# Graph convolutions on one core: larger dense and gathered units, two PSUM banks, and a wait of Pool for each step's gathers

**Trace summary.** One profiled execution on the slowest core, in us unless ns is written; L12 is line 12 of the kernel. 1 busy time (PEld: TensorE's weight loads), 2 busy tenths in 40 slices (PEclk: granted clock), 3 DMA queues, 4 the chain that ended last, 5 costly groups with the idle time before them and its releaser, 6 DMA issues.

```text
span 9187.3 us, 158945 instructions
## 1 busy us (share of the span) xinstructions
PE 7676.3 (84%) x40104; PEld 5150.7 (56%) x40104; DVE 5133.5 (56%) x17514; ACT 2954.4 (32%) x6502; POOL 6720.8 (73%) x6696
## 2 busy tenths in 40 slices
PE   5578888888888888887599999999968999999996
PEld 4344444444444444444366666666655666666664
DVE  6678888888888888887523333332232333333323
ACT  4456666666666666665200000000000000000000
POOL 4777777777777777775477777777747777777774
PEclk8789999999999999998699999999978999999997
DMA  5347777777777777775378888888766888788876
GB/s 173 91 140 223 221 221 220 220 222 219 221 220 222 222 222 216 222 223 173 126 261 278 276 282 277 276 280 275 271 209 221 278 280 278 272 279 282 276 269 222
DMA packets 1329032, 2149.87 MB, mean 234 GB/s; under 512 B 306427, under 2 KB 1079948, under 8 KB 1328700
## 3 DMA queue, kind: packets, MB, share of 16 engines
q10 hardware_dynamic: 142400, 986.64, 30.2%
q1 hardware_dynamic: 925996, 684.95, 25.0%
q0 software_dynamic: 260560, 477.49, 18.3%
HBM read 1587.45 MB, written 560.99 MB: 234 GB/s over the span
## 4 chain that ended last, share of the span: by engine, by line
POOL 54%; issue 30%; DMA 6%; PE 5%; DVE 2%; ACT 1%; POOLq 1%; DVEq 0%; SPq 0%; ACTq 0%
POOL hid L910 20%; POOL hid L954 16%; POOL feat_in L954 11%; POOL rows_more L954 5%; DMA hid<-src_table,src_ids 3%; PE bd L1160 2%; DMA hid<-conv_table,hid 1%; PE bd L1109 1%; ACT msg L1279 1%; POOLq L526 1%; PE sg L1147 1%; DVE hid L1565 1%; DMA out_nodes<-s_c 0%; DMA hid<-in_src 0%; DMA feat_in<-feat_src 0%
## 5 line engine op out<-in xcount | busy, mean ns | idle before, releaser
L910 POOL DMA_INDIRECT hid<-src_table,src_ids x3127 | 3153.5, 1008 | 984.6 <-issue 931.2
L1160 PE MATMUL bd<-ring,table_sb 128*96 128x280 f32 x13720 | 3396.9, 407 | 2.0
L1160 PEld LDWEIGHTS bd<-ring,table_sb 128*96 128x96 f32 x13720 | 2260.2, 167 | 1045.8 <-issue 127.0
L954 POOL DMA_INDIRECT hid<-conv_table,hid x1724 | 1695.4, 983 | 587.8 <-issue 543.0
L1056 PE MATMUL bd<-one_hot_dst,one_hot_src 128*128 128x343 bf16 x8400 | 1464.1, 310 | 494.1 <-DVE one_hot_src L1609 299.8
L1056 PEld LDWEIGHTS bd<-one_hot_dst,one_hot_src 128*128 128x128 bf16 x8400 | 717.3, 97 | 1271.9 <-DVE one_hot_src L1609 746.8
L954 POOL DMA_INDIRECT feat_in<-conv_table,hid x1152 | 1140.8, 990 | 351.1 <-issue 350.2
L1287 ACT ACTIVATE blocks<-bd 128x686 f32<-128x686 f32 x1400 | 1104.7, 789 | 414.5 <-PE bd L1056 414.3
L1850 DVE TENSOR_TENSOR conv_hot<-iota_now,hid 128x512 f32<-128x512 f32 x144 | 100.1, 695 | 1950.9 <-DMA hid<-in_weight 1950.9
L1392 ACT ACTIVATE side_out<-bd,side_flag 96x280 f32<-96x280 f32 x70 | 34.2, 489 | 3313.7 <-PE bd L1160 3313.7
L1888 DVE TENSOR_TENSOR acc<-acc,side_out 96x7 f32 x2800 | 466.2, 166 | 893.3 <-issue 560.3
(11 more groups left out here) (226 smaller groups left out, 6557.2 us busy)
## 6 DMA issues: line engine op xcount, KB each, us to landing
ring<-adjacency ACTq DMA_DIRECT2D x980, 980.0 KB
adjacency<-blocks SPq DMA_DIRECT2D x700, 686.0 KB
attr<-in_attr SPq DMA_DIRECT2D x392, 128.0 KB
hid<-src_table,src_ids POOLq DMA_INDIRECT x3127
hid<-conv_table,hid POOLq DMA_INDIRECT x1724
feat_in<-conv_table,hid POOLq DMA_INDIRECT x1152
conv_table<-table_sb SPq DMA_DIRECT2D x28, 336.0 KB, 4.6
feat_half<-feat_keep SPq DMA_DIRECT2D x56, 168.0 KB, 4.5
```

Of the source, the lines that this page charges most:

```text
L910: pool.indirect_dma_start(out=hid[s][:, t, :], out_offset=None, in_=src_rows, in_offset=bass.IndirectOffsetOnAxis(ap=src_ids[s // 2][:, j: ...
L954: pool.indirect_dma_start(out=conv_g[j][slot][:, t, :], out_offset=None, in_=conv_rows[l], in_offset=bass.IndirectOffsetOnAxis(ap=conv_ids ...
L1160: op = nc.tensor.matmul(side_ps, table_sb[:, D * k:D * (k + 1)], ring[slot][:, :, QUAD_FANS * b:QUAD_FANS * (b + 1)], start=(k == 0), stop ...
```

**Starting point.**

| | us |
|---|---|
| median of 3 executions | 9188.27 (9183.64 to 9210.27) |
| profiled execution | 9189.13 (span 9187.3) |
| TensorE busy | 7676.3 (84%) |
| Pool busy | 6720.8 (73%) |
| VectorE busy | 5133.5 (56%) |
| ScalarE busy | 2954.4 (32%) |

**Reference program.**

```python
def _gcn_conv(x, edge_index, edge_weight, W, b):
    ...
    norm = dinv[row] * w * dinv[col]
    msg = norm[:, None] * h[row]
    out = jax.ops.segment_sum(msg, col, num_segments=n)
    return out + b

for W, b, Wr, br in layers:          # two of them
    h_in = x
    xc = _gcn_conv(x, edge_index, edge_weight, W, b)
    g = jax.nn.sigmoid(h_in @ Wr + br)
    x = jax.nn.relu((1.0 - g) * h_in + g * xc)
```

**Change tried.** A unit now has 72 dense tiles and four steps of 24 gathers, and there are 18 units instead of 35. So 1296 tiles of a convolution are dense and 1840 are gathered. A dense product has 504 columns and alternates between two PSUM banks; the ring has four pieces, each 18 quads wide, where it had seven of ten quads. Two half chunks of the mixing step fall into each unit instead of one, and their two products follow each other. Pool waits after the last gather of a step until that step's gathers of the last group have landed, before it goes on to the next step.

```diff
-UNIT_QUADS = 10
+UNIT_QUADS = 18
 SIDE = QUAD * UNIT_QUADS
-UNITS = 35
+UNITS = 18
...
-UNIT_GROUPS = 2 * STEP_GROUPS
+UNIT_STEPS = 4
+UNIT_GROUPS = UNIT_STEPS * STEP_GROUPS
...
-STEPS = LEAD_STEPS + 2 * UNITS
+STEPS = LEAD_STEPS + UNIT_STEPS * UNITS
...
-RING = 7
-SEGMENT_AFTER = (1, 3, 6, 8, 10, 13)
-ADD_PARTS = 4
+HALF_PIECES = PIECES // 2
+RING = 4
+RING_TURNS = 2 * PIECES // RING
+MIX_UNITS = HALVES // 2
...
+SEGMENT_AFTER = tuple(-(-(m + 1) * PIECES // UNIT_GROUPS) - 1 for m in range(UNIT_GROUPS))
+ADD_PARTS = 6
...
-    gate_ps = own_ps = px[0:D, 0:HALF]
-    side_ps = const[0:D, 0:FANS].rearrange("r (q z) -> r q z", q=UNIT_QUADS)
+    gate_ps, own_ps = pa[0:D, 0:HALF], pa[0:D, 512:512 + HALF]
+    side_ps = [px[0:D, 0:FANS], const[0:D, 0:FANS]]
...
                     for slot in slots_of(k):
                         g = group_of(k, slot)
                         gather_group(n0 + g, j, slot, CONV_SPARED[g] if isinstance(g, int) else 0)
+                    wait_apart(pool, s_rows[j][STEP_GROUPS - 1], rows_gathered(m, j, STEP_GROUPS - 1))
 
                 def conv_unit(u, n0, c0):
-                    for k in (LEAD_STEPS, LEAD_STEPS + 1):
-                        gather_step(u * 2 + k, k % 2, u + k // 2, n0, c0)
+                    for k in range(LEAD_STEPS, LEAD_STEPS + UNIT_STEPS):
+                        gather_step(u * UNIT_STEPS + k, k % 2, u * 2 + k // 2, n0, c0)
...
-                def conv_unit(u, n0, u0, h0, r0, mix, s=cv[l]):
-                    loaded = pe.snap(r0 + u)
-                    pe.wait_ge(s["out"], u0 + u + OUT_CREDIT)
+                def conv_unit(u, w, n0, u0, h0, loaded, mix, s=cv[l]):
+                    pe.wait_ge(s["out"], u0 + u + (OUT_CREDIT - 1))
                     for i in range(PIECES):
-                        piece(i, loaded)
+                        piece(w, i, loaded)
                         if i in SEGMENT_AFTER:
                             m = SEGMENT_AFTER.index(i)
                             unit_segment(m, u, n0)
```

More of the change, by code:

```diff
@@ L98 @@
 PIECE_Z = PIECE_BLOCKS * QUAD_FANS
-RING = 7
-SEGMENT_AFTER = (1, 3, 6, 8, 10, 13)
-ADD_PARTS = 4
+HALF_PIECES = PIECES // 2
+RING = 4
+RING_TURNS = 2 * PIECES // RING
+MIX_UNITS = HALVES // 2
+MIX_AFTER = (2, 8)
+MIX_STEPS_AT = (1, 3)
+TANH_AFTER = (6, 12)
+SEGMENT_AFTER = tuple(-(-(m + 1) * PIECES // UNIT_GROUPS) - 1 for m in range(UNIT_GROUPS))
+ADD_PARTS = 6
 ADD_PART = SIDE // ADD_PARTS
@@ L109 @@
 SEG_CREDIT, ACC_CREDIT, SIDE_CREDIT = 2 * STEP_GROUPS, STEP_GROUPS, 1
-BUILT_CREDIT, EVAC_CREDIT, EATEN_CREDIT, OUT_CREDIT = SLOTS, 1, RING, 1
-SLICES = 5
+BUILT_CREDIT, EVAC_CREDIT, EATEN_CREDIT, OUT_CREDIT = SLOTS, 1, RING, 2
+SLICES = 6
 SLICE = SIDE_TILES // SLICES
@@ L182, in build @@
         feat_src = dram("feat_src", [HALVES, D, HALF])
-        adjacency = [dram(f"adjacency{i}", [RING, P, SIDE_QUADS, PIECE_Z]) for i in range(2)]
+        adjacency = [dram(f"adjacency{i}", [HALF_PIECES, P, SIDE_QUADS, PIECE_Z]) for i in range(2)]
         feat_keep = [dram(f"feat_keep{l}", [HALVES, D, HALF]) for l in range(2)]
@@ L214, in build @@
             feat_half = sb_in(conv_phase, "feat_half", [D, HALF])
-            side_out = sb_in(conv_phase, "side_out", [D, FANS])
         work_end = sb("work_end", [P, 1752])
@@ L238, in build @@
             setup_edges = sb_in(node_phase, "setup_edges", [P, TILES + 2 * GROUPS])
-        node_end = sb("node_end", [P, 5 * SIDE_TILES + 2 * BLOCKS * QUAD_FANS + SLOTS * (2 * P + Z_PAD)])
+        node_end = sb("node_end", [P, max(5 * SIDE_TILES + 2 * BLOCKS * QUAD_FANS + SLOTS * (2 * P + Z_PAD),
+                                          RING * UNIT_QUADS * PIECE_Z + GROUP * D)])
         feat_space = [sb(f"feat_in{p}", [P, CHUNK]) for p in range(2)]
@@ L312, in build @@
         rows_own = [hid_all[:, GROUP * D * b:GROUP * D * (b + 1)] for b in range(STEP_GROUPS)]
-        rows_of = [[feat_space[0][:, 0:GROUP * D], feat_space[1][:, 0:GROUP * D], rows_own[0]],
-                   [rows_own[1], rows_own[2], rows_more[:, :]]]
+        rows_of = [[feat_space[0][:, 0:GROUP * D], rows_own[0], rows_own[1]],
+                   [feat_space[1][:, 0:GROUP * D], rows_own[2], rows_more[:, :]]]
         hots_of = [[hot_own[0][:, :], x_c[0][:, 0:GROUP * WINDOW], x_c[1][:, 0:GROUP * WINDOW]],
@@ L323, in build @@
         side_base = streams[0:1, 6 * STEP_TILES:6 * STEP_TILES + SIDE].bitcast(I32)
+        side_out = streams[0:D, 6 * STEP_TILES + SIDE:6 * STEP_TILES + SIDE + FANS]
         side_diag = prod[:, :, :].rearrange("p t f -> p (t f)")[:, 0:P]
@@ L430, in build @@
         s_ring = [sem(f"ring{i}_in") for i in range(RING)]
-        mx = {k: sem(f"mix_{k}") for k in ("in", "gate", "own", "tanh", "steps", "done", "out")}
+        mx = {k: sem(f"mix_{k}") for k in ("in", "gate", "tanh", "steps", "done", "out")}
         cb = [{k: sem(f"comb{l}_{k}") for k in ("in0", "in1", "steps", "kept")} for l in range(2)]
@@ L558, in edge_pass @@
                         iteration(it, n0 + it, False, False, None)
+                with eng.Fori(1 + SLICES * SLICE_ITERS, BUILD_FROM) as it:
+                    iteration(it, n0 + it, False, False, None)
                 for o in range(alone):
@@ L651, in store_blocks @@
                 wait_apart(sp, s_evac, nb * OCTET + (QUAD * (h + 1) + EVAC_CREDIT))
-                kept = blocks[h][:, :, :].rearrange("p (i c b) z -> p i c (b z)", i=2, c=RING)
+                kept = blocks[h][:, :, :].rearrange("p (i c b) z -> p i c (b z)", i=2, c=HALF_PIECES)
                 for i in range(2):
@@ L774, in conv_unit @@
                     if mix:
-                        wait_apart(sp, m["done"], h0 + u + 1)
-                        load_mix_half(u)
-                    if more:
-                        for k in (LEAD_STEPS, LEAD_STEPS + 1):
-                            load_step_after(k % 2, u + k // 2, u * 2 + k, n0, late)
+                        wait_apart(sp, m["done"], h0 + u * 2 + 1)
+                        load_mix_half(u * 2)
+                    for k in range(UNIT_STEPS):
+                        if more or k < UNIT_STEPS - 2:
+                            step = k + LEAD_STEPS
+                            load_step_after(step % 2, u * 2 + step // 2, u * UNIT_STEPS + step, n0, late)
+                        if mix and k == 1:
+                            wait_apart(sp, m["done"], h0 + u * 2 + 2)
+                            store_mix_half(u * 2)
+                            load_mix_half(u * 2 + 1)
                     wait_apart(sp, s["added"], nu + SIDE_CREDIT)
@@ L782, in conv_unit @@
                     if mix:
-                        wait_apart(sp, m["done"], h0 + u + 2)
-                        store_mix_half(u)
+                        wait_apart(sp, m["done"], h0 + u * 2 + 3)
+                        store_mix_half(u * 2 + 1)
                 sp.sem_inc(cv[l]["seg"], SEG_CREDIT)
@@ L807, in _ @@
                         load_step_after(k % 2, k // 2, k, n0, late)
-                    with sp.Fori(0, HALVES) as u:
+                    with sp.Fori(0, MIX_UNITS) as u:
                         conv_unit(u, n0, u0, h0, late, True, True)
-                    with sp.Fori(HALVES, UNITS - 1) as u:
+                    with sp.Fori(MIX_UNITS, UNITS - 1) as u:
                         conv_unit(u, n0, u0, h0, late, False, True)
@@ L1152, in unit_segment, with piece @@
                     k, slot = LEAD_STEPS + i // STEP_GROUPS, i % STEP_GROUPS
[L1153 to L1157, removed]
+                    segment(u * UNIT_STEPS + k, k % 2, u * 2 + k // 2, slot, n0)
+                def piece(w, i, loaded, s=cv[l]):
+                    turn, slot = divmod(PIECES * w + i, RING)
+                    pe.wait_ge(s_ring[slot], loaded * (16 * RING_TURNS) + (16 * turn + 16))
                     for b in range(PIECE_BLOCKS):
                         k = PIECE_BLOCKS * i + b
-                        op = nc.tensor.matmul(side_ps, table_sb[:, D * k:D * (k + 1)],
+                        op = nc.tensor.matmul(side_ps[w].rearrange("r (q z) -> r q z", q=UNIT_QUADS), table_sb[:, D * k:D * (k + 1)],
                                               ring[slot][:, :, QUAD_FANS * b:QUAD_FANS * (b + 1)],
@@ L1163, in piece, with mix_products @@
                     op.then_inc(s["eaten"], 1)
-                def mix_gate(h, m=mx, l=l):
+                def mix_products(h, m=mx, l=l):
                     pe.wait_ge(m["in"], h * 32 + 32)
                     pe.wait_ge(m["done"], h + 1)
[L1168 to L1172, removed]
-                def conv_unit(u, n0, u0, h0, r0, mix, s=cv[l]):
-                    loaded = pe.snap(r0 + u)
-                    pe.wait_ge(s["out"], u0 + u + OUT_CREDIT)
+                    nc.tensor.matmul(gate_ps, conv_w[l][:, D:H2], feat_half[:, :], start=True, stop=True)
+                    nc.tensor.matmul(own_ps, conv_w[l][:, 0:D], feat_half[:, :], start=True, stop=True).then_inc(m["gate"], 1)
+                def conv_unit(u, w, n0, u0, h0, loaded, mix, s=cv[l]):
```

(65 more changed lines are left out.)

**After the run.** Run time went up by 8.8%.

| | before | after |
|---|---|---|
| median, us | 9192.46 (9183.64 to 9210.27) | 10001.33 (9983.79 to 10041.07) |
| ratio to before | | 1.088 (95% interval 1.0863 to 1.0897) |
| span of the profiled execution, us | 9187.3 | 9988.0 |

A forecast was written before the change was run, and what follows sets the result against it. The prediction took Pool's gathers to bound the convolutions: 9188 + 273 (added gathers) + 570 (landing waits) + 20 (ends), about 10050 us. Range 9800 to 10280 us, with a 0.92 chance of slower.

The forecast's parts named there:

- Pool is the limit, not TensorE: In the convolutions, Pool's gathers and the issue time between them set the pace; TensorE stands idle until gathers land.
- the 7% fewer columns: Dense products in the convolutions: about 250 us less of TensorE's 3397 us, giving nothing because TensorE isn't last.
- The wait: Pool stands still for a landing once per step, 154 steps in all, at 3.7 us each: 570 us.
- the lower of its two values: Landing after a gather's end on Pool: 3.3 us of 3.3 and 5.7 us seen; 3.7 us taken, nearer the lower.
- The added gathers: On Pool's path, 104 more gathers per convolution at 1.31 us each: 136 us per convolution, about 273 us for both.
- The ends: At each convolution's end, adding the last unit's 72 instead of 40 tiles lies open: some 20 us for both.
- The message-passing phase: The phase with its own gathers was assumed to keep them and its time, adding nothing to the sum.

**Why the prediction was right.**

The main cause is that Pool, which sets the pace of both convolutions, now stands still after each step of 24 gathers until the last of them has landed, and then needs a restart: 3.67 us more per step than before, 575 us with some smaller gaps. With that wait as the only change to the kernel before, the time rose to 1.0621 of before (1.0603 to 1.0638), 577 us; with everything changed but the wait it rose to 1.0228 (1.0211 to 1.0245), 214 us; with both, to 1.088.

- **Pool is the limit, not TensorE.** The prediction read this from the chain of waits, though TensorE was busy for 1513 of 1600 us and Pool for only 1221. It holds: with two of every seven dense products left out the time was 0.9998 of before (0.9988 to 1.0008). Pool's busy time leaves out the 0.30 us between two gathers; with them, 1245 gathers at 1.285 us fill the 1600 us to the end. For the same reason the 7% fewer columns gave nothing.
- **The wait.** The prediction took 3.7 us for each of 154 steps, 570 us. The trace shows 152 boundaries between steps, with gaps of 604 us together, 3.97 us each; less the 0.30 us that Pool takes between any two gathers, 3.67 us. Fourteen gaps of 1.5 us, each between the first and the second gather of a step, add 17 us. In all 575 us. That the size came out so near is in part luck. The prediction put all of the 3.7 us down to the landing, from two places where TensorE had taken up the rows 3.3 and 5.7 us after the gather ended on Pool. By the semaphore updates in the changed kernel's trace the landing took only 2.61 us after that end, in the mean of the 152 boundaries, and Pool began its next gather 1.36 us after the landing. That restart, 1.06 us more than the usual 0.30 us and some 160 us in all, was not in the prediction; it made up for a landing shorter than the one assumed.
- **Why the landing was shorter.** The prediction leaned on the lower of its two values because the adjacency traffic is spread over more time. The traces support this: at 57 of the 152 boundaries no load of the ring moved data between the start of the gather and its landing, and the landing took 1.49 us after the gather's end in the mean (1.43 to 1.94); at the other 95 it took 3.28 us (1.46 to 5.85). In the kernel before with the wait put in, which loads 1400 tiles instead of 1296, loads ran at 137 of 142 boundaries, and the landing took 2.93 us in the mean of all. This compares places within traces; no run takes the loads away.
- **How long a landing takes.** One gather brings 128 rows of 96 four-byte numbers, 49,152 bytes. The Trainium skill, "DMA: Bandwidth & Descriptors", section "Anatomy of one DMA — SWDGE (gpsimd) path", gives 2.0 us plus the bytes at 436 GB/s for one transfer, an estimate of 2.1 us here, and says that most of it is the wait for the confirmation of the last byte. This case's trace comes near it where no load of the ring ran (one landing 2.43 us after the gather began on Pool) and not where one did (5.65 us); there the measured values decide. How much of a landing is that confirmation no run here shows.
- **The added gathers.** 104 more in each convolution were put at 1.31 us each, 273 us. They cost 1.285 us each, 267 us: the 1800 us that the prediction divided by 1372 gathers ran some 45 us past the first convolution's end. The changed kernel without the wait shows no gap over 0.3 us inside its convolutions, which last 2346.7 and 2344.3 us from first to last gather, against 2223.7 and 2227.1 us for the kernel before with two of every seven dense products left out, which was timed beside it and has the gathers of before. That is 240 us more, about the added gathers less a wait of 11 us after the first gather of each convolution, which is gone.
- **The ends.** Put at 20 us; the stretch between the convolutions grew by 13 us and that after the second by 5 us.
- **The message-passing phase** was assumed to keep its time. It ends 25 us earlier; Pool's own gathers there took 3125.5 us instead of 3153.5 us. No run isolates this; it goes with 1296 tiles of adjacency built instead of 1400, and not with the wait: in the four runs timed beside each other the first gather of the convolutions came at 4597 and 4599 us in the two kernels with 1400 tiles, without and with Pool's wait, and at 4560 and 4569 us in the two with 1296, without it and with it one group earlier.

The sum from the two traces, in us: gaps +575, added gathers +267, the first wait of each convolution -21, gathers that are 0.003 to 0.004 us shorter -13, together 808 for the convolutions; the ends +18; message passing -25; 801, which is the difference of the two spans (9988.0 - 9187.3). The prediction's 10050 us stands against 10001 us; the shorter message-passing phase and the first waits, neither of which it counted, are most of the difference.

**What to carry to other kernels.**

Find the engine whose instructions follow each other without a gap, counting the fixed time between them, before weighing busy shares: here the engine at 76% busy was the limit, and the one at 95% was not. An engine that issues transfers back to back should not wait for its youngest one: here it paid the landing and a restart, 3.67 us each time. The same wait on transfers that are eight issues older, which had landed by then, cost nothing (1.0225 of before, against 1.0228 without any wait). To move work from TensorE to gathers costs Pool its full price per gather when Pool is the limit.

**What was not expected of the hardware.**

The landing of a gather of the same size varied from 1.43 to 5.85 us after Pool was done with it, and the long ones came while a load of the ring moved data. A wait that stopped Pool cost more than the landing: from the landing to the next gather it took 1.04 to 1.79 us, 1.36 in the mean. A wait for what had landed before cost nothing beyond the usual 0.30 us between two gathers: in the changed kernel with its wait moved one group earlier no gap is longer than 0.32 us. Pool's pace in between was the same in every kernel, with and without the wait: 0.97 to 0.98 us for a gather in the mean, and 0.30 us between two. Where the 1.5 us between the first and second gather of some steps come from stays open; they appear, seven per convolution, only in the two kernels in which Pool waits for the last group.
